# FFN weight, statistics and norm in separately placed steps; three PSUM banks for projections and a ring of four

### Which function is being tuned?

```python
qkv = silu(causal_conv4(x @ W_qkv)); q, k, v = split(qkv)        # 16 heads of 128
a, bb, gate = split(x @ W_ab)
beta = 2 * sigmoid(bb); g = -exp(A_log) * softplus(a + dt_bias)
q = l2norm(q) / sqrt(128); k = l2norm(k)
o = gated_delta_rule(q, k, v, g, beta)     # S = S*exp(g); S += k (v - kS)*beta; o = qS
o = rmsnorm(o * silu(gate)) * o_norm_w     # per head
x = layernorm(x + o @ W_o)
alpha = max(mean(abs(W)), eps)             # FFN weight, ternary
q_w = clip(round(W / alpha), -1, 1) * alpha
q_x = per-token 8-bit rounding of x
x = layernorm(x + q_x @ q_w.T + bias)
```

### What was edited?

Entries that held a whole chain are cut into links with places of their own in the list: f1 into its load (f1l) and its sum (f1); f2 into load (f2l), scale (f2a), clip (f2b), output (f2c); pm into p1 to p5 and the store pm; ct into ct and cl; the normed output leaves ss and becomes "on". The load of a step's rows (rl) is split in two (rl, rl3), and the first comes earlier. The eight PSUM banks are dealt anew: projections get three (pD) instead of two, the ring pA four instead of five.

```diff
@@ -24,7 +24,9 @@
 NF = 64
 NV = 48
 WR = 6
-NB = 5
+NB = 4
+MID = {10: "p1", 11: "p3", 12: "p5", 13: "ct"}
+END = {9: "pk", 10: "p2", 11: "p4", 12: "pm", 13: "cl"}
 
 
 class Eng:
@@ -84,6 +86,15 @@
                 dense.append((0.0, ("sqp", i - 1)))
             if 2 <= u <= 9:
                 dense.append((0.4, ("sqm", i - 2)))
+            if u in MID:
+                dense.append((0.3 if u == 13 else 0.0, (MID[u], s)))
+            f = i - 12 * 16
+            if 4 <= s < 12 and u % 2 == 0:
+                dense.append((0.0, ("f1l", (s - 4) * 8 + u // 2)))
+            if 0 <= f < 128 and u % 2:
+                dense.append((0.0, ("f2a", f // 2)))
+            if 2 <= f <= 128 and u % 2 == 0:
+                dense.append((0.0, ("f2c", f // 2 - 1)))
             dense.append((1.05, ("pj", i, 2)))
             dense.append((1.05, ("pj", i, 3)))
             if u == 0 and g == 0:
@@ -93,17 +104,16 @@
                 dense.append((0.0, ("x", ti + 1)))
             if u == 2:
                 dense.append((0.0, ("gh", s)))
-            if u == 9:
-                dense.append((0.0, ("pk", s)))
-                dense.append((0.0, ("pm", s)))
-            if u == 13:
-                dense.append((0.3, ("ct", s)))
+            if u in END:
+                dense.append((0.0, (END[u], s)))
             if 4 <= s < 12 and u % 2 == 1:
                 dense.append((0.0, ("f1", (s - 4) * 8 + u // 2)))
             if s == 11 and u == 15:
                 dense.append((0.1, ("fa",)))
-            if 12 <= s < 20 and u % 2 == 1:
-                dense.append((0.0, ("f2", (s - 12) * 8 + u // 2)))
+            if 0 <= f < 128:
+                dense.append((0.0, ("f2b", f // 2) if u % 2 else ("f2l", f // 2)))
+            if f == 128:
+                dense.append((0.0, ("f2s",)))
             if 20 <= s < 28 and u % 8 == 4:
                 dense.append((0.0, ("wc", (s - 20) * 2 + u // 8)))
         ends.append(len(dense))
...
@@ -134,26 +144,26 @@
 
         L = []
         for c, t in enumerate((0.0, 0.06, 0.22, 0.32)):
-            L += [(t, ("kt", s, c)), (t + 0.012, ("E", s, c)), (t + 0.024, ("gram", s, c))]
+            L += [(t, ("kt", s, c)), ((0.004, 0.005, 0.190, 0.191)[c], ("E", s, c)), (t + 0.03, ("gram", s, c))]
             L.append(((0.12, 0.40, 0.62, 0.82)[c], ("em", s, c)))
-            t0, t1 = ((0.05, 0.50), (0.11, 0.56), (0.52, 0.95), (0.58, 0.99))[c]
+            t0, t1 = ((0.06, 0.50), (0.11, 0.56), (0.52, 0.95), (0.58, 0.99))[c]
             chain = [("mask", s, c), ("At", s, c)] + [("lev", s, c, lev) for lev in range(7)]
             L += [(t0 + (t1 - t0) * j / 8, x) for j, x in enumerate(chain)]
         return L
 
     def serial(s):
-        L = [(0.94, ("rl", s + 2))] if s + 2 < NS else []
+        L = [(0.88, ("rl", s + 2)), (0.955, ("rl3", s + 2))] if s + 2 < NS else []
         for c in range(4):
             t = 0.25 * c
             if s >= 4 or c:
                 L.append((t + 0.001, ("dec", s, c)))
             L += [(t + 0.01, ("R", s, c)), (t + 0.06, ("w", s, c)), (t + 0.11, ("o", s, c)),
-                  (t + 0.125, ("S", s, c)), (t + 0.185, ("ss", s, c))]
+                  (t + 0.125, ("S", s, c)), (t + 0.185, ("ss", s, c)), (t + 0.215, ("on", s, c))]
         return L
 
     def emit(it):
         k = it[0]
-        if k in ("mask", "dec", "rl"):
+        if k in ("mask", "dec", "rl", "rl3", "on"):
             out.append(it)
             return 0
         if k == "gram":
...
@@ -452,24 +463,30 @@
             elif k == "rl":
                 s = it[1]
                 w.wait_ge(s_mps, 16 * (s + 1))
-                w.wait_ge(s_mm["ss"], 4 * (s - 1))
+                w.wait_ge(s_mm["ss"], 4 * (s - 1) - 1)
                 w.wait_ge(s_lE, 16 * 3)
                 for j in range(3):
                     e.dma_start(out=lST[4 * j:4 * j + 4, (s % 2) * 512:(s % 2 + 1) * 512].rearrange("h (c t) -> h c t", c=4),
                                 in_=mp_s[s, j, :, :].rearrange("(c h) t -> h c t", h=4)).then_inc(s_as[s % 2], 16)
-                e.dma_start(out=indb[12:19, (s % 2) * D:(s % 2 + 1) * D],
-                            in_=mp_s[s, 3:10, :, :].rearrange("j p t -> j (p t)")).then_inc(s_as[s % 2], 16)
-            elif k == "ss":
-                _, s, c, _ = it
+                e.dma_start(out=indb[12:19, (s % 2) * D:(s % 2) * D + 1536],
+                            in_=mp_s[s, 3:10, 0:12, :].rearrange("j p t -> j (p t)")).then_inc(s_as[s % 2], 16)
+            elif k == "rl3":
+                s = it[1]
+                w.wait_ge(s_mps, 16 * (s + 1))
+                w.wait_ge(s_mm["ss"], 4 * (s - 1))
+                e.dma_start(out=indb[12:19, (s % 2) * D + 1536:(s % 2 + 1) * D],
+                            in_=mp_s[s, 3:10, 12:16, :].rearrange("j p t -> j (p t)")).then_inc(s_as3[s % 2], 16)
+            elif k == "on":
+                _, s, c = it
                 w.wait_ge(s_on, 4 * s + c + 1)
                 e.dma_start(out=of_s[(s // 4) * 4 + c, :, (s % 4) * 512:(s % 4 + 1) * 512],
                             in_=ofst[:, :]).then_inc(s_of, 16)
-            elif k == "f1":
+            elif k == "f1l":
                 b = it[1]
                 w.wait_ge(s_fu, b)
                 e.dma_start(out=fw[:, :],
                             in_=ffn_t[:, b * 512:(b + 1) * 512]).then_inc(s_fl, 16)
-            elif k == "f2":
+            elif k == "f2l":
                 b = it[1]
                 w.wait_ge(s_fu, 64)
                 w.wait_ge(s_fo, b)
...
@@ -585,10 +602,10 @@
                 ti = i // NF
                 if hf == 0:
                     w.wait_ge(s_wq[i % WR], 16 * (i // WR + 1))
-                    w.wait_ge(s_cv, i - 1)
+                    w.wait_ge(s_cv, i - 2)
                 sl, wl = (ti % 2) * 8192, (i % WR) * 2048
                 for kt in range(4 * hf, 4 * hf + 4):
-                    mm = e.matmul(pD[i % 2][:, :], wq[:, wl + kt * 128: wl + (kt + 1) * 128],
+                    mm = e.matmul(pD[i % 3][:, :], wq[:, wl + kt * 128: wl + (kt + 1) * 128],
                                   xf[:, sl + kt * T1: sl + (kt + 1) * T1], start=kt == 0, stop=kt == 15)
                 if hf == 3:
                     mm.then_inc(s_pj, 1)
...
@@ -810,18 +829,20 @@
                 w.wait_ge(s_sqm, 8 * s + 8)
                 w.wait_ge(s_m4, s)
                 e.activation(lnkq, pS[0:16, 0:256], AF.Ln, bias=L2EPS).then_inc(s_lkq, 1)
-            elif k == "pm":
+            elif k == "p2":
                 s = it[1]
                 w.wait_ge(s_m4, s + 1)
                 e.activation(egs[:, :], gc[:, 127:128], AF.Exp)
                 e.activation(em1, m1, AF.Exp)
                 e.activation(m4, m4, AF.Exp)
                 e.activation(ee, ee, AF.Exp, bias=LNEE).then_inc(s_em, 1)
-            elif k == "f2":
+            elif k == "f2a":
                 b = it[1]
                 w.wait_ge(s_fl, 16 * (64 + b + 1))
                 w.wait_ge(s_fal, 1)
                 e.activation(fw[:, :], fw[:, :], AF.Copy, bias=MAGIC, scale=alpha_t[:, 1:2]).then_inc(s_fr, 1)
+            elif k == "f2c":
+                b = it[1]
                 w.wait_ge(s_fk, b + 1)
                 w.wait_ge(s_tn, 16 * b)
                 e.activation(ftrn[:, :], fw[:, :], AF.Copy, bias=-MAGIC).then_inc(s_fo, 1)
...
@@ -941,7 +966,7 @@
                 e.tensor_copy(piece(2), m2)
                 e.tensor_copy(piece(5), m1)
                 e.drain().then_inc(s_mp, 1)
-            elif k == "ct":
+            elif k == "cl":
                 s = it[1]
                 w.wait_ge(s_ctm, s + 1)
                 if s >= 3:
...
@@ -1044,8 +1069,8 @@
                 if s >= 4 or c:
                     w.wait_ge(s_dec, n_dec(s, c))
                 e.tensor_tensor(state(S_sb, s), pA[u[0]][:, :], state(S_sb, s), op.add).then_inc(s_ev[k], 1)
-            elif k == "ss":
-                _, s, c, u = it
+            elif k == "on":
+                _, s, c = it
                 G = 4 * s + c
                 w.wait_ge(s_rs, G + 1)
                 w.wait_ge(s_of, 16 * G)
```

More of the change, by code:

```diff
@@ L183, in schedule @@
     finish(0)
-    out.append(("rl", 0))
+    out += [("rl", 0), ("rl3", 0)]
     run(front(0))
@@ L190, in schedule @@
                 owed[0] = 9.0
-                out.append(("rl", 1))
+                out += [("rl", 1), ("rl3", 1)]
             run(serial(s) + front(s + 1))
@@ L315, in stage_a @@
     tails = wo_sb[:, 31744:31744 + 2 * NV * 3]
-    pD = [psm(ea, "pD0", 512), psm(ea, "pD1", 512)]
+    pD = [psm(ea, f"pD{i}", 512) for i in range(3)]
     pS = psm(ea, "pS", 512)
@@ L335, in stage_a @@
     s_as = [sem("rows_ld0"), sem("rows_ld1")]
+    s_as3 = [sem("last_rows_ld0"), sem("last_rows_ld1")]
     s_of = sem("of_st")
@@ L479, in sync_fn @@
                     tern_store(b - 1)
-                if b == 63:
-                    tern_store(63)
+            elif k == "f2s":
+                tern_store(63)
             elif k == "wo":
@@ L605, in tensor_fn @@
```

(20 more changed lines are left out.)

### What does the profiler show before the change?

One profiled execution on the slowest core, in us unless ns is written; L12 is line 12 of the kernel. 1 busy time (PEld: TensorE's weight loads), 2 busy tenths in 40 slices (PEclk: granted clock), 3 DMA queues, 4 the chain that ended last, 5 costly groups with the idle time before them and its releaser, 6 DMA issues. The chain is left out here.

```text
span 5016.2 us, 88389 instructions; the slowest of 8 cores (4983.5 to 5016.2 us)
## 1 busy us (share of the span) xinstructions
PE 4387.5 (87%) x28674; PEld 2307.9 (46%) x28674; DVE 2395.9 (48%) x5007; ACT 2613.0 (52%) x4487; POOL 1132.5 (23%) x1241
## 2 busy tenths in 40 slices
PE   7988988888887787778789899999989769999998
PEld 3544444444444443444445455444545434444444
DVE  2555554455444444444445555545555634444443
ACT  2455555555555555555556556556655434444443
POOL 2222222222222122222222222222322111111111
PEclk9999999999999998899899999999999879999999
DMA  9546555555554554555555557555555232222221
GB/s 153 101 93 112 111 107 100 109 107 107 101 103 103 102 109 91 104 106 102 105 110 105 99 105 122 102 102 101 99 96 92 87 132 93 84 98 92 96 93 68
DMA packets 212168, 514.49 MB, mean 103 GB/s; under 512 B 33541, under 2 KB 109976, under 8 KB 202384
## 3 DMA queue, kind: packets, MB, share of 16 engines
q0 software_dynamic: 83920, 294.19, 35.9%
q1 hardware_dynamic: 127808, 214.66, 13.7%
HBM read 736.03 MB, written 75.24 MB: 162 GB/s over the span
## 5 line engine op out<-in xcount | busy, mean ns | idle before, releaser
L591 PE MATMUL pD<-wo_sb 128*128 128x512 bf16 x8192 | 2084.2, 391 | 180.1 <-ACT vgb L770 121.9
L591 PEld LDWEIGHTS pD<-wo_sb 128*128 128x128 bf16 x8192 | 756.3, 100 | 961.5 <-issue 318.7
L1016 DVE TENSOR_TENSOR txz<-pA,txz 128x512 bf16<-128x512 f32 x1024 | 650.7, 684 | 242.5 <-PE pA L697 240.7
L759 ACT ACTIVATE xp<-pA 128x512 bf16<-128x512 f32 x896 | 510.8, 594 | 211.9 <-PE pA L690 166.6
L504 POOL DMA_DIRECT2D wo_sb<-w_t x512 | 294.7, 577 | 1055.3 <-PE pD L591 991.5
L533 POOL TENSOR_TENSOR wo_sb<-kqb 128x512 bf16<-128x512 bf16 x256 | 264.5, 1033 | 960.6 <-ACT kqb L770 902.0
L1141 PE MATMUL psA<-wo_sb,ofsb 128*128 128x512 bf16 x2048 | 455.2, 381 | 9.0 <-DMA ofsb<-of_s 9.0
L1164 PE MATMUL psB<-tern_sb,qxT 128*128 128x512 bf16 x2048 | 449.4, 380 | 5.8 <-DVE qxT L1258 5.8
L697 PE MATMUL pA<-txz,xp 128*128 128x256 bf16 x2048 | 335.6, 275 | 103.9 <-ACT xp L759 85.2
L770 ACT ACT_TABLE_LOAD x258 | 331.0, 1283 | 138.1 <-PE pD L606 112.6
L1052 DVE SCALAR_TENSOR_TENSOR ofst<-og,wnorm,rsb 128x512 bf16<-128x512 bf16 x128 | 108.2, 846 | 518.4 <-ACT rsb L860 518.4
(11 more groups left out here) (170 smaller groups left out, 5694.0 us busy)
## 6 DMA issues: line engine op xcount, KB each, us to landing
wo_sb<-w_t POOLq DMA_DIRECT2D x512, 512.0 KB, 5.9
wo_sb<-dg_s SPq DMA_DIRECT2D x336, 128.0 KB, 3.5
fw<-ffn_t SPq DMA_DIRECT2D x128, 256.0 KB, 3.7
xin<-x SPq DMA_DIRECT2D x32, 1024.0 KB, 5.0
y<-yb SPq DMA_DIRECT2D x32, 1024.0 KB, 4.7
wo_sb<-xT POOLq DMA_DIRECT2D x32, 512.0 KB, 12.6
of_s<-ofst SPq DMA_DIRECT2D x128, 128.0 KB, 2.7
ofsb<-of_s SPq DMA_DIRECT2D x32, 512.0 KB, 5.5
```

What stands on the lines that cost most here:

```text
L591: mm = e.matmul(pD[i % 2][:, :], wq[:, wl + kt * 128: wl + (kt + 1) * 128], xf[:, sl + kt * T1: sl + (kt + 1) * T1], start=kt == 0, stop=k ...
L759: return e.activation(dst, src, AF.Copy, bias=0.0, scale=1.0)
L1016: e.tensor_tensor(v[:, 2 * j:2 * j + 2, 0:2, :], pA[u[0]][:, :].rearrange("p (h z t) -> p h z t", h=2, z=2), v[:, 2 * j:2 * j + 2, 0:3:2, ...
```

### What were the times without the change?

| engine | busy us | share of span | instructions |
|---|---|---|---|
| TensorE matmul (PE) | 4387.5 | 87% | 28,674 |
| VectorE (DVE) | 2395.9 | 48% | 5,007 |
| ScalarE (ACT) | 2613.0 | 52% | 4,487 |
| GpSimd (POOL) | 1132.5 | 23% | 1,241 |

### What happened to the run time?

Run time went down by 5.7%.

The kernel became faster by 5.7%: the ratio to the kernel before is 0.9433, with a 95% interval of 0.9411 to 0.9454. Some 5014 us became some 4732 us; the profiled execution took 4733.43 us.

The account below looks back on a forecast made before the run. Stage A was taken to set the time, with TensorE on its path. About -220 us (FFN chains) + 60 (ring) - 10 (statistics, norm) = -170 us gave 4,845 us, range 4,740 to 4,950.

Parts of the forecast that it names:

- TensorE holds the path in stage A: Stage A: TensorE sets the time as long as the other engines empty PSUM in time; the last stage is untouched.
- TensorE's waits for a projection bank: FFN rounding steps: TensorE waits 115 us for ScalarE, itself in the FFN chain; links and a third bank should help.
- the excess of the FFN stretches over the late steps: Eight rounding and eight summing steps in stage A: about 210 and 117 us extra; two thirds of 327 us gained.
- the split statistics and norm elsewhere: Outside the FFN steps: splitting the statistics and norm was to gain 10 us.
- The wait in the norm: Summing steps: VectorE waits 131.6 us for the norm's reciprocal root; the norm now gets a head start.
- the ring of four: Over 3,500 ring fills in all may each wait for an eviction one place nearer; charged 60 us.
- The rival: A quarter of ring fills wait 0.6 us more, some 540 us: about 5,220 us; chance of slower 0.05.

### Why was the prediction right in its direction and wrong in its size?

**The outcome.** The kernel went from about 5,014 to 4,732 us, 282 us. That is the difference of two larger effects. With the new list (the chains cut into links, and some entries moved) and the old banks (two for projections, a ring of five) it took 4,543 us, 470 us less than before. Taking one bank from the ring cost 198 us of that (4,742 us with two and four, one bank left unused), and giving that bank to the projections returned some 10 us, which is not clear of noise. The main cause of the gain is the new list, 470 us: where ScalarE or VectorE used to stand inside a long entry while TensorE waited for a bank or an operand that it would free further down, there are now other entries between the links.

**What was right.** The prediction held that TensorE holds the path in stage A and loses it where ScalarE and VectorE stand in chains, and that the steps and the third bank together end TensorE's waits for a projection bank. TensorE's idle time before projections fell from 180 to 2 us. The steps did most of this: with them and two banks, 35 of 176 us of these waits were left. It forecast faster, and it was.

**The step that failed: the gain was sized too small.** The prediction took the excess of the FFN stretches over the late steps, 327 us, as all that the FFN chains could give back, counted two thirds of it (some 220 us) and gave 10 us to the split statistics and norm elsewhere. So it took the late steps, which hold no link of the FFN chain, nearly for a floor. With the new list and the old banks 470 us were won, and in two places: the excess fell from 307 to 38 us (by the starts of the steps in the traces), and a late step from 114.1 to 107.6 us, which in 32 steps is some 210 us. As far as the runs show it, the reason is in the chains that recur in each step. The statistics were the largest single part: put back into one entry in the changed kernel they cost 144 us, more than the FFN chains (117 us) and the norm (54 us). In such an entry VectorE waits for ScalarE and works off some two dozen small operations; with it TensorE stood 58.1 us for VectorE's operand Rb and 34.2 us for its masks, against 10.6 and 0.5 us in the changed kernel. The wait in the norm, which the prediction named beside that for the FFN load, was by far the longest of VectorE's (518 us in all) and worth the least: 318 us of it put back moved the time by 54 us.

**The cost was sized too small as well.** The prediction charged 60 us for the ring of four, with no run or row that priced a bank. With the new list and two projection banks, a ring of four costs 198 us against one of five: TensorE's idle time until ScalarE has freed a ring bank rose from 69.2 to 169.7 us, and on the same core 72 us were added to the busy time of the same 28,674 matmuls. An estimated 34 of these 72 us are the clock's: after one wait of 2.73 us, the granted clock was 0.54 and 12 projection matmuls took 4.95 us, where they took 3.01 us behind a wait of 0.29 us. The waits have their reason in the list. The doubling levels of two chunks follow each other directly, up to three fills of the ring each, so up to six in a row. With five banks the sixth fill takes the bank of the first, with four the fifth does. An estimate from the list, with the matmul durations of the trace: fills whose bank had been filled less than 1 us of TensorE's work earlier are some 320 of 3,579 with five banks, and twice as many with four.

**Where they met.** The two errors have opposite signs, 470 us against some 230 and 198 against 60 us. They cancel in part, and that the sum missed by only 112 us (170 forecast, 282 measured) is luck. In the changed kernel itself the late steps stand at 113.5 us, so there the ring took back what the list had won, and 50 us are left of the excess. The time fell just below the lowest that was thought likely, 4,740 us. The rival, that the ring would make the kernel slower, was wrong for the whole change but right for the banks taken alone: with the old list and the new banks the kernel took 5,157 us, 2.9% more than before.

**What stays open.** With the new banks, the new list brings 425 us (5,157 to 4,732 us), and 110 us of that are not put down to a single part. The earlier loads of the rows, the moved entries of the delta rule, and what the parts bring only together were not tried apart. Among the moved entries a rival stands untested: with the Exps called E in pairs ScalarE does fewer loads of function tables, and that alone may be worth a good part of the 110 us.

### What carries over to other kernels?

When each engine walks one list in order, cut every entry in which it waits for another engine, also the small ones that recur in each step; a stretch that looks calm in the profile is no floor as long as such entries are in it. Before moving a PSUM bank from one use to another, price both sides alone. In the kernel before, TensorE showed 176 us of waits for projection banks and 136 us for ring banks; in the kernel with the new list the bank was worth some 10 us to the first and 198 us to the second. Read a wait by who stands in it: 318 us of VectorE's waits in the norm cost 54 us, while 100 us more of TensorE's waits at the ring went with 198 us.

### What did the runs show of the hardware?

A short pause of TensorE cost more than itself here: after 2.73 us of waiting the matmuls behind it ran at a granted clock of 0.54, 4.95 instead of 3.01 us for 12 of them. With the new list TensorE was busy at the lower clock for 73 us of the kernel with a ring of five, and for 142 us with a ring of four. Over the kernel the mean granted clock on the slowest core went from 0.947 before to 0.975, and to 0.983 with the new list and the old banks. The order of the list also sets how often ScalarE loads function tables: 518 loads before and 428 after, 1.28 us each, so 115 us less of its time. Where two Exps of the delta rule stand next to each other they share a load (114 to 37 loads there), and the split statistics cost 64 loads more.
